# Identity products in four pauses of a mixer block's front

## The chip, the cores and the metric

The kernel is one program that runs on the 8 NeuronCores of one Trainium2 chip, each on its own data. The time is the device time of the slowest core, in microseconds (us). Each core has a matrix engine (TensorE, PE in the profile), a vector engine (DVE), a scalar engine (ACT), GpSimd (POOL), and SyncE (SP), whose queue here only issues transfers.

## The reference

Four sequences of 512 tokens with 512 features go through two blocks; each core computes 256 tokens of one of them. In words, with `c` a small conditioning vector:

```
mod = silu(c) @ wmod                       # six rows of 512: shift, scale and gate, twice
h   = layernorm(x) * (1 + ca) + sa
proj = h @ in_proj_w.T                     # gate (8192), x (8192), B and C (1024 each), dt (128)
x, B, C = silu(causal_conv4(proj part) + conv_b)
dt  = softplus(dt + dt_bias)
y   = state-space recurrence over (x, B, C, dt) + D * x      # 128 heads of 64, 8 groups
out = grouped_rmsnorm(y * silu(gate)) * norm_w @ out_w.T
x   = x + ga * out
x   = x + gb * (base product + two routed LoRA experts of layernorm(x) * (1 + cb) + sb)
```

## The kernel before

All five engines run instruction lists written out by hand; the order of calls in each engine's function is the order of the work, and semaphores tie the lists together. There is no planner. The 8 groups of heads are the outer loop. In one group (index `g`) TensorE makes ten projection blocks (`project(g, j)`: 128 channels by up to 512 tokens) and four gate blocks (`gate(T, h)`). Each float32 operand is split into a float16 high and a float16 low part, so a block is 3 products for each of 4 feature slices: 12 matmuls, all recorded at lines 480 to 482, in the helper `three`. They go in turn to three PSUM banks; a block may start only when the bank it takes over has been read (`claim_proj`, line 484 on).

A projection block is read by ACT (`tap0`, line 993, output `z`) and then by three DVE instructions (`tap`, line 1480, output `z`), which make the 4-tap convolution. The DVE also makes the low parts of weights (line 1472), and ACT their high parts (line 984), from float32 pieces of 512 KB. These pieces come through a ring of five slots named `raw` (line 326). A load may be issued only when the piece that had its slot five loads earlier is used up, and SP issues the loads strictly in order.

The front, which this case is about, does the following on TensorE (from line 721), one call after the other:

1. `turn_x(0)` to `turn_x(3)` (line 634): transposes of the four normalized token tiles, 4 transposes each, in float32, with the identity as one operand. `turn_x(1)` stands behind `turn_x(0)`; then come the column sums, then `turn_x(2)` and `turn_x(3)`.
2. `first_columns(0)` and `first_columns(1)` (line 641): 4 products each of 128x128 by one column. They sum the rows of `mod` that make the first shift and scale. The DVE prepares them (`weighted`, lines 1581 to 1588). Each frees a slot of the ring: the load of the third weight piece behind the two `mod` rows ("x", 0, 1) waits for the first one, the load of ("x", 0, 2) for the second, and the load of ("g", 0, 0, 1) is issued right behind that.
3. `project(0, 0)`, which waits slice by slice for the high and low parts of h (`hT_hi`, `hT_lo`); then `dt_product`, `project(0, 1)` (260 tokens wide), `project(0, 2)`, `gate(0, 0)`, `project(0, 3)`, `project(0, 4)`, `project(0, 5)` and so on. `project(0, 4)` takes the bank of `project(0, 2)` and waits for the third `tap` of that block.
4. Later, at the end of the front, `prefix_state(0, 0)` (line 587), the first state product of group 0.

The dt path stands between: ACT reads `dt_product`'s bank (lines 1103, 1104) behind its weight pieces in program order, and a chain of some fifteen small DVE and ACT instructions on `x_hi` (lines 1641 to 1680) follows.

`ident` is a 128x128 float32 tile, made by POOL at the start. `ybank` is a PSUM bank that nothing uses before `pre_transposes`, which comes after `project(0, 6)`.

Of the kernel before, what the change touches and what calls it, by code (L numbers as in the profile page):

```python
# [12 lines left out]
P = 128  # L13
# [85 lines left out]
def build(nc, x_in, w_in, wdt_in, conv_in, small_in, d_in, nw_in, bb_in, c_in, out):  # L99
    with ExitStack() as ctx:  # L100
        def sb(name, shape, dt=F32):
            return ctx.enter_context(nc.sbuf_tensor(name, shape, dt))

        def sem(name):
            return ctx.enter_context(nc.semaphore(name))
# [42 lines left out]
        ident = sb("ident", [P, P])  # L148
# [27 lines left out]
        def ln_part(own, k):  # L176
            return ln_bank[2 * own + k // 2][:, k % 2 * PRE:(k % 2 + 1) * PRE]

        def raw_at(*p):
            return raw[:, PIDX[p] % NR, :]  # L180
# [19 lines left out]
        sbank, ybank, obank = banks[NPB + NXB:8]  # L200
# [9 lines left out]
        const_done, ident_done, iota_done, silu_done, bn_done, mv_done, ve_done, lnr_done, xn_done, lnT_done = (  # L210
            sem(n) for n in ("const_done", "ident_done", "iota_done", "silu_done", "bn_done", "mv_done", "ve_done", "lnr_done", "xn_done", "lnT_done"))
# [40 lines left out]
        def width(j):  # L252
            return MT * P + CPAD if j == JC else L
# [35 lines left out]
        def wait_split(eng, p):  # L289
            kind = [x for x in POOLP if x[0] == p[0]]  # L290
            if p in kind:
                eng.wait_ge(lop_done[p[0]], kind.index(p) + 1)
            else:
                eng.wait_ge(lo_done[p[0]], piece_no(p) + 1 - sum(piece_no(x) < piece_no(p) for x in kind))

        def proj_bank(p):
            return proj[PPOS[p] % NPB]

        def x_bank(p):
            return xbk[XPOS[p] % NXB]  # L300
# [170 lines left out]
        def _(pe):  # L471
            mm, tr = nc.tensor.matmul, nc.tensor.transpose

            def three(out_ap, pairs, n_k, parts=None):
                for k in range(n_k):
                    if parts is not None:
                        for part in parts:
                            pe.wait_ge(part, k + 1)
                    ah, al, bh, bl = pairs(k)
                    mm(out_ap, ah, bh, start=(k == 0), stop=False)  # L480
                    mm(out_ap, ah, bl, start=False, stop=False)  # L481
                    last = mm(out_ap, al, bh, start=False, stop=(k == n_k - 1))  # L482
                return last

            def claim_proj(p):
                i = PPOS[p] - NPB
                if i >= 0:
                    q = PROJ[i]
                    if q[0] == "A":
                        pe.wait_ge(t3_done, blk_no(q[1], q[2]) + 1)  # L490
                    elif q[0] == "G":
                        pe.wait_ge(gs_done, 2 * q[1] + q[2] + 1)
# [40 lines left out]
            def project(g, j):  # L533
                p = ("A", g, j)
                claim_proj(p)
                wait_split(pe, ("x", g, j // 2))
                s, b, w = (g * NPAIR + j // 2) % NXP, j % 2, width(j)
                three(proj_bank(p)[:, 0:w], lambda k: (wx_hi[:, s, b, k, :], wx_lo[:, s, b, k, :], hT_hi[:, k, L - w:L], hT_lo[:, k, L - w:L]),
                      KT, (hlp_done, hl_done) if p == ("A", 0, 0) else None).then_inc(a_done, 1)

            def gate(T, h):
                g, m = divmod(T, MT)
                p = ("G", T, h)
                claim_proj(p)
                if m == 0:
                    for kp in range(KT // 2):
                        wait_split(pe, ("g", g, h, kp))
                u, t0 = (2 * g + h) % NWG, PRE + m * P
                three(proj_bank(p)[:, :], lambda k: (hT_hi[:, k, t0:t0 + P], hT_lo[:, k, t0:t0 + P], wg_hi[:, u, k, :], wg_lo[:, u, k, :]),
                      KT).then_inc(g_done, 1)  # L550
# [79 lines left out]
            def turn_x(t):  # L630
                pe.wait_ge(ident_done, 2)
                pe.wait_ge(xn_done, t + 1)
                for k in range(KT):
                    r = tr(ln_part(t // PT, k)[:, t % PT * P:(t % PT + 1) * P], xs[:, t, k * P:(k + 1) * P], ident[:])
                r.then_inc(lnT_done, 1)

            def sum_columns(bank, at, r):
                pe.wait_ge(const_done, 3)
                pe.wait_ge(ws_done[r], 4)
                for k in range(KT):  # L640
                    i = mm(bank[:, at + k:at + k + 1], raw_at("m", r, 0)[:, k * P:(k + 1) * P], ones[:, 0:1], start=True, stop=True)
                i.then_inc(mr_done[r], 1)

            def first_columns(r):
                sum_columns(sbank, r * KT, r)
# [6 lines left out]
            def gate_row(r):  # L652
# [2 lines left out]
                pe.wait_ge(ws_done[r], 4)  # L655
                mm(x_bank(p)[:, :], ones[:], raw_at("m", r, 0)[:, 0:D], start=True, stop=True).then_inc(mr_done[r], 1)

            def dt_product():
                pe.wait_ge(dwl_done, 1)
                three(obank[:, :], lambda k: (dtw_hi[:, k, :], dtw_lo[:, k, :], hT_hi[:, k, :], hT_lo[:, k, :]), KT, (hlp_done, hl_done)).then_inc(dtps_done, 1)  # L660
# [58 lines left out]
                mm(proj_bank(("FB", i))[:, :], f_hwT[i], f_lb, start=False, stop=True).then_inc(fo_ps, 1)  # L719

            turn_x(0)
            turn_x(1)
            first_columns(0)
            first_columns(1)
            turn_x(2)
            turn_x(3)
            project(0, 0)
            dt_product()
            project(0, 1)
            project(0, 2)  # L730
            gate(0, 0)
            project(0, 3)
            project(0, 4)
            project(0, 5)
            b_transposes(0)
# [230 lines left out]
        def _(act):  # L966
            A = nc.scalar.activation

            def split_hi(*p):
                piece_loaded(act, p)  # L970
                if p[0] == "x":
                    n = p[1] * NPAIR + p[2] - NXP
                    if n >= 0:
                        act.wait_ge(a_done, blk_no(n // NPAIR, 2 * (n % NPAIR) + 1) + 1)
                elif p[0] == "g":
                    n = 2 * p[1] + p[2] - NWG
                    if n >= 0:
                        act.wait_ge(g_done, 2 * (MT * (n // 2) + MT - 1) + n % 2 + 1)
                else:
                    wait_pos(act, op_done, MT * p[1])  # L980
                    act.wait_ge(nws_done, 1)
                parts = piece_parts(p)
                for q, (hi, _, r, scale) in enumerate(parts):
                    ins = A(hi, r, ACT.Copy, scale=scale)  # L984
                    if q == len(parts) - 1:
                        ins.then_inc(hi_done[p[0]], 1)
# [1236 lines left out]
        def _(pool):  # L2223
# [52 lines left out]
            def split_lo_0(*p):  # L2276
                pool.wait_ge(hi_done[p[0]], piece_no(p) + 1)
                parts = piece_parts(p)
                for _, _, r, scale in parts:
                    G.tensor_scalar(r, r, scale, None, ALU.mult).then_inc(lop_step[p[0]], 1)  # L2280
                n = len(parts) * [x for x in POOLP if x[0] == p[0]].index(p)
                for q, (hi, lo, r, _) in enumerate(parts):
                    pool.wait_ge(lop_step[p[0]], n + q + 1)
                    ins = G.tensor_tensor(lo, r, hi, ALU.subtract)
                    if q == len(parts) - 1:
                        ins.then_inc(lop_done[p[0]], 1)
# [226 lines left out]
```

## Time and profile before

| | |
|---|---|
| time, median of 3 runs | 589.3 us (588.91 to 589.46) |
| profiled execution: time, span of the slowest core (core 2) | 593.72 us, 591.9 us |
| busy on core 2: PE, DVE, ACT, POOL | 92%, 91%, 77%, 54% |
| instructions of PE (matmuls and as many weight loads) | 3217 |
| span of cores 0 to 7 | 585.1, 581.8, 591.9, 583.9, 585.8, 581.5, 583.7, 588.0 us |
| granted TensorE clock of cores 0 to 7, mean over the span | 0.994, 0.996, 0.984, 0.993, 0.996, 0.996, 0.996, 0.993 |

A matmul's record shows how long it took from its start to its end in the pipeline; of a stream of them, the distance between starts is what one costs. [...] Ahead of the first change of clock that the trace records, the clock column says 1.00 whatever the clock is, so in the first microseconds the distance of the starts tells more.

### The profile page before, as it was taken

How to read it: one execution, taken by the hardware profiler on the slowest of the kernel's cores; microseconds unless marked ns; L12 is line 12 of the kernel's file. 1: busy time of each engine (PE TensorE's matmuls, PEld its weight loads, DVE VectorE, ACT ScalarE, POOL GpSimd, SP SyncE). 2: the span in 40 equal slices, each digit the busy share in tenths (PEclk: the TensorE clock that was granted, in tenths of full speed). 3: DMA queues.
4: the chain of work that ended last, by engine and by line, in shares of the span. 5: the costliest groups of instructions: out<-in, count | busy, mean ns of one | idle time of the engine just before them, and what ended most of it. 6: DMA issues, size and time to landing. Idle time of an engine off the chain costs nothing.

```text
span 591.9 us, 9732 instructions; the slowest of 8 cores (581.5 to 591.9 us)
## 1 busy us (share of the span) xinstructions
PE 546.4 (92%) x3217; PEld 290.3 (49%) x3217; DVE 537.2 (91%) x779; ACT 456.5 (77%) x838; POOL 320.6 (54%) x249
## 2 busy tenths in 40 slices
PE   1777999999999999999999999999989998979786
PEld 1433554555555555545554555555545554534343
DVE  5778998999899989998999899999999999999774
ACT  1575998889789887989798979987688896658431
POOL 2226698955456535553554445555564585426831
PEclk9987999999999999999999999999989999999999
DMA  8756133556343633562255433442552542334400
GB/s 237 209 166 210 48 106 90 185 196 206 110 133 114 214 108 104 183 200 93 101 168 158 173 107 108 178 143 106 179 173 78 184 156 91 114 133 179 143 0 36
DMA packets 24369, 83.18 MB, mean 141 GB/s; under 512 B 3072, under 2 KB 3584, under 8 KB 24320
## 3 DMA queue, kind: packets, MB, share of 16 engines
q1 hardware_dynamic: 24032, 82.56, 43.1%
q8 instruction: 26, 0.43, 0.3%
q14 instruction: 23, 0.19, 0.1%
q10 hardware_dynamic: 288, 0.00, 0.0%
HBM read 81.90 MB, written 0.66 MB: 139 GB/s over the span
## 4 chain that ended last, share of the span: by engine, by line
PE 54%; DVE 26%; issue 8%; ACT 4%; POOL 4%; DMA 3%; SPq 0%; DVEq 0%; ACTq 0%; POOLq 0%
PE bank L480 14%; PE bank L481 13%; PE bank L482 13%; DVE z L1480 7%; DMA raw<-in_w 3%; DVE wo_lo L1472 3%; PE bank L566 3%; PE bank L587 3%; PE bank L601 3%; DVE dec L1523 2%; PE bank L620 2%; DVE wx_lo L1472 2%; PE bank L594 1%; DVE g_sb L1536 1%; DVE gT_lo L1545 1%
## 5 line engine op out<-in xcount | busy, mean ns | idle before, releaser
L1480 DVE SCALAR_TENSOR_TENSOR z<-bank,conv_c,z 128x511 f32<-128x511 f32 (+3 forms) x240 | 169.0, 716 | 12.8 <-ACT z L993 11.0
L480 PE MATMUL bank<-hT_hi,wx_hi 128*128 128x512 f16 (+1 forms) x320 | 120.1, 375 | 6.4 <-DVE z L1480 4.3
L481 PE MATMUL bank<-hT_lo,wx_hi 128*128 128x512 f16 (+1 forms) x320 | 119.8, 374 | 0.0
L482 PE MATMUL bank<-hT_hi,wx_lo 128*128 128x512 f16 (+1 forms) x320 | 119.7, 374 | 0.0
L2254 POOL TENSOR_TENSOR g_sb<-g_sb,yin 128x512 f32<-128x512 f32 x32 | 50.5, 1580 | 104.1 <-DVE g_sb L1536 66.9
L993 ACT ACTIVATE z<-bank,conv_c 128x512 f32<-128x512 f32 x80 | 60.3, 755 | 46.2 <-PE bank L482 46.2
L2247 POOL TENSOR_TENSOR s_lo<-dec,s_hi 128x1024 f16<-128x1024 f32 x32 | 70.2, 2192 | 25.1 <-ACT s_hi L1057 25.1
L1049 ACT ACTIVATE dec<-dec,cols 128x128 f32<-128x128 f32 x256 | 76.7, 390 | 0.2
L2229 POOL TENSOR_TENSOR x_lo<-xdt,x_hi 128x512 f16<-128x512 f32 x32 | 41.2, 1288 | 49.8 <-ACT x_hi L1031 49.8
L1472 DVE SCALAR_TENSOR_TENSOR wx_lo<-raw,wx_hi 128x1024 f16<-128x1024 f32 x40 | 51.1, 1277 | 4.1 <-ACT wx_hi L984 4.1
L480 PE MATMUL bank<-wo_hi,gT_hi 128*128 128x512 f16 x128 | 49.7, 389 | 3.6 <-DVE gT_lo L1545 3.5
L480 PE MATMUL bank<-wg_hi,hT_hi 128*128 128x512 f16 x128 | 49.3, 385 | 3.4 <-DVE z L1480 3.4
L984 ACT ACTIVATE wx_hi<-raw 128x1024 f16<-128x1024 f32 x40 | 42.0, 1052 | 12.8 <-DMA raw<-in_w 12.8
L480 PEld LDWEIGHTS bank<-hT_hi,wx_hi 128*128 128x128 f16 x320 | 31.7, 99 | 38.0 <-DVE z L1480 5.8
L2261 POOL TENSOR_TENSOR g_sb<-g_sb,sg 128x512 f32<-128x512 f32 x32 | 47.7, 1494 | 4.0 <-ACT sg L1063 3.7
L482 PE MATMUL bank<-wo_hi,gT_lo 128*128 128x512 f16 x128 | 49.7, 388 | 0.0
L481 PE MATMUL bank<-wo_lo,gT_hi 128*128 128x512 f16 x128 | 49.6, 388 | 0.0
L482 PEld LDWEIGHTS bank<-hT_hi,wx_lo 128*128 128x128 f16 x320 | 31.7, 99 | 35.8 <-issue 2.5
L481 PE MATMUL bank<-wg_lo,hT_hi 128*128 128x512 f16 x128 | 49.1, 384 | 0.0
L482 PE MATMUL bank<-wg_hi,hT_lo 128*128 128x512 f16 x128 | 49.0, 383 | 0.0
L1472 DVE SCALAR_TENSOR_TENSOR wo_lo<-raw,nw,wo_hi 128x512 f16<-128x512 f32 x56 | 48.6, 909 | 0.0
L1015 ACT ACTIVATE xc<-z 128x512 f32<-128x512 f32 x64 | 39.5, 624 | 11.6 <-DVE z L1480 11.5
(187 smaller groups left out, 1238.4 us busy)
## 6 DMA issues: line engine op xcount, KB each, us to landing
raw<-in_w SPq DMA_DIRECT2D x119, 512.0 KB, 4.7
dec<-cum_dram SPq DMA_DIRECT2D x32, 512.0 KB, 4.7
xpre<-in_x SPq DMA_DIRECT2D x4, 256.0 KB, 4.6
raw<-in_x SPq DMA_DIRECT2D x2, 256.0 KB, 3.8
out<-xc SPq DMA_DIRECT2D x2, 256.0 KB, 2.0
S<-in_wdt SPq DMA_DIRECT2D x1, 256.0 KB, 11.9
raw<-in_w SPq DMA_DIRECT2D x1, 256.0 KB, 2.5
raw<-in_bb SPq DMA_DIRECT2D x1, 256.0 KB, 3.3
```

What stands on the lines that cost most here:

```text
L480: mm(out_ap, ah, bh, start=(k == 0), stop=False)
L481: mm(out_ap, ah, bl, start=False, stop=False)
L482: last = mm(out_ap, al, bh, start=False, stop=(k == n_k - 1))
L984: ins = A(hi, r, ACT.Copy, scale=scale)
L993: A(z[:, n % 3, 0:w], proj_bank(("A", g, j))[:, 0:w], ACT.Identity, bias=conv_w(g, j, 4), scale=conv_w(g, j, 3)).then_inc(t0_done, 1)
L1049: r = A(v, v, ACT.Exp, bias=cols[:, 3 * (T % MT), c:c + 1], scale=-1.0)
L1472: ins = V.scalar_tensor_tensor(lo, r, scale, hi, op0=ALU.mult, op1=ALU.subtract)
L1480: V.scalar_tensor_tensor(zv, proj_bank(("A", g, j))[:, 0:w - s], conv_w(g, j, 3 - s), zv, op0=ALU.mult, op1=ALU.add).then_inc((t1_done, t2 ...
L2229: G.tensor_tensor(x_lo[:, g % 2, q, :], xdt[:, n % NXD, :], x_hi[:, g % 2, q, :], ALU.subtract).then_inc(xlo_done, 1)
L2247: G.tensor_tensor(s_lo[:, h, :], dec[:, u % ND, :], s_hi[:, h, :], ALU.subtract).then_inc(slo_done, 1)
L2254: G.tensor_tensor(v, v, by(yin[:, h, :], CQ), ALU.add).then_inc(add_done, 1)
L2261: G.tensor_tensor(v, v, by(sg[:, h, T % NSG, :], CQ), ALU.mult).then_inc(gm_done, 1)
```

## The change

A helper `keep_warm(n, bank)` issues `n` products of the identity by itself, 128x128 by 128 columns in float32, to the first 128 columns of a bank, each overwriting the last. Nothing reads them. It waits only for the identity to exist, which `turn_x(0)` ahead of it has already waited for. It is called four times, always with `ybank`: 11 products behind `turn_x(0)`, 4 behind `first_columns(0)`, 4 behind `turn_x(3)` and so right ahead of `project(0, 0)`, and 10 behind `project(0, 3)`. Other engines' lists and all semaphores are as before.

```diff
@@ -655,6 +655,11 @@
+            def keep_warm(n, bank):
+                pe.wait_ge(ident_done, 2)
+                for _ in range(n):
+                    mm(bank[:, 0:P], ident[:], ident[:], start=True, stop=True)
+
@@ -719,17 +724,21 @@
             turn_x(0)
+            keep_warm(11, ybank)
             turn_x(1)
             first_columns(0)
+            keep_warm(4, ybank)
             first_columns(1)
             turn_x(2)
             turn_x(3)
+            keep_warm(4, ybank)
             project(0, 0)
             dt_product()
             project(0, 1)
             project(0, 2)
             gate(0, 0)
             project(0, 3)
+            keep_warm(10, ybank)
             project(0, 4)
```

## Rows read from the trace of the kernel before

**Rows 1.** The view of the cores: span, mean granted clock.
```profile
core 2: 591.9 us, clock 0.984
core 5: 581.5 us, clock 0.996
core 7: 588.0 us, clock 0.993
```

**Rows 2.** Core 2, chain that ended last: start, duration, what.
```profile
19.90 11.52 DMA raw<-in_w
...
47.99 0.76 DVE z L1480
```

**Rows 3.** Core 2, ACT in time: start, duration, instruction, [idle before <- releaser].
```profile
31.44 1.06 ACT L984 ACTIVATE wg_hi<-raw 128x1024 f16<-128x1024 f32 x1 [2.70 <-DMA raw<-in_w]
```

**Rows 4.** Core 2, PE in time, around the third block.
```profile
45.33 0.38 PE L482 MATMUL bank<-hT_hi,wx_lo 128*128 128x512 f16 x1
48.80 0.61 PE L480 MATMUL bank<-hT_hi,wx_hi 128*128 128x512 f16 x1 [3.08 <-DVE z L1480]
...
53.89 0.63 PE L480 MATMUL bank<-hT_hi,wx_hi 128*128 128x512 f16 x1
```

**Rows 5.** Core 0, PE in time: start of project(0, 4) and first state product.
```profile
47.90 0.61 PE L480 MATMUL bank<-hT_hi,wx_hi 128*128 128x512 f16 x1 [3.09 <-DVE z L1480]
63.78 1.88 PE L587 MATMUL bank<-xpre,Btok 128*128 128x512 f32 x4
```

**Rows 6.** Core 5, PE in time: pauses, first state product, first transpose of the last block.
```profile
10.74 1.08 PE L634 MATMUL bank<-ident,xpre 128*128 128x128 f32 x4 [3.42 <-DVE xpre L1574]
...
43.72 0.63 PE L482 MATMUL bank<-hT_hi,wx_lo 128*128 128x512 f16 x1
45.90 0.39 PE L480 MATMUL bank<-hT_hi,wx_hi 128*128 128x512 f16 x1 [1.55 <-DVE z L1480]
...
60.59 1.88 PE L587 MATMUL bank<-xpre,Btok 128*128 128x512 f32 x4
...
563.50 0.60 PE L687 MATMUL bank<-ident,xpre 128*128 128x128 f32 x4
```

**Rows 7.** Core 2, PE in time: first state product, first transpose of the last block.
```profile
66.15 1.02 PE L587 MATMUL bank<-xpre,Btok 128*128 128x512 f32 x2
574.01 0.60 PE L687 MATMUL bank<-ident,xpre 128*128 128x128 f32 x4
```

**Rows 8.** Core 2, PE in time, the front up to the second block.
```profile
13.10 1.09 PE L634 MATMUL bank<-ident,xpre 128*128 128x128 f32 x4 [5.63 <-DVE xpre L1574]
14.54 1.84 PE L641 MATMUL bank<-ones,raw 128*128 128x1 f32 x8 [0.36 <-DVE raw L1588]
17.37 1.83 PE L641 MATMUL bank<-ones,raw 128*128 128x1 f32 x8 [0.99 <-DVE raw L1588]
19.07 1.95 PE L634 MATMUL bank<-ident,xpre 128*128 128x128 f32 x8
23.05 0.59 PE L480 MATMUL bank<-hT_hi,wx_hi 128*128 128x512 f16 x1 [2.04 <-DVE hT_lo L1625]
...
27.26 0.38 PE L481 MATMUL bank<-hT_lo,wx_hi 128*128 128x512 f16 x1
```

**Rows 9.** Core 2, PE in time, later: one product's distance; column sums at the high clock.
```profile
67.87 0.38 PE L580 MATMUL bank<-CT,BT 128*128 128x128 f32 x2
68.09 0.38 PE L480 MATMUL bank<-hT_hi,wx_hi 128*128 128x512 f16 x1
...
532.48 0.95 PE L641 MATMUL bank<-ones,raw 128*128 128x1 f32 x8
```

**Rows 10.** Core 2, waits of SP's queue, 0 to 60 us: in total, times, longest.
```profile
SPq L326 <- PE bank L641: 10.1, 1, 10.1
```

**Rows 11.** Core 2, table of stretches: busy by engine, clock, DMA share, GB/s.
```profile
16.00:18.00 2.00, 1.01 (x6) 0.96 (x6) 1.96 (x4) 1.06 (x1) 0.00 (x0) 1.00 0.20 76
18.00:31.00 13.00, 10.96 (x45) 6.12 (x46) 9.21 (x20) 7.79 (x16) 3.53 (x4) 1.00 0.91 228
```

## The prediction

> **What bounds the kernel now.** I read the view of the cores first. The chip's time is that of its slowest core, and one program with equal work ends between 581.5 and 591.9 us [rows 1]. So the question is what makes a core late, and whether the change takes it away on the late ones.
>
> Next I cut each span in three by two marks in the list of TensorE in order of time: the first state product and the first transpose of the last block. On core 5 they lie at 60.59 and 563.50, so the body is 502.9 us [rows 6]; on core 2 at 66.15 and 574.01, so 507.9 us [rows 7]. Core 2 is 5.6 us later at the first mark and 5.0 us longer behind it, and the rest (18 us) is equal. What is lost in the front is not caught up: both engines of the body are over 90% busy. A microsecond won on the path of the front is therefore a microsecond of the span.
>
> In the front the chain of waits of core 2 does not run over TensorE most of the time. It goes from a weight piece asked for at 19.90 and landed 11.5 us later [rows 2] to ACT, which stands idle for 2.70 us until it splits that piece at 31.44 [rows 3], then through the small dt instructions of ACT and DVE to the tap that ends at 48.75 [rows 2], and there to `project(0, 4)` [rows 4]. TensorE is on that chain in two places: ahead of the piece, where the column sums free the ring's slots, and at `project(0, 4)`.
>
> Last, the clock. [...] `project(0, 0)` on core 2 begins at the low level at 23.05 and reaches the high one at 27.26 [rows 8]; `project(0, 4)` has its first twelve matmuls in 5.09 us, from 48.80 to 53.89, behind a pause of 3.08 us [rows 4].
>
> **The change part by part.** A product of 128 columns in float32 costs 0.22 us at the high clock: the score product starts at 67.87 and the next matmul at 68.09 [rows 9]. At the low clock it is twice that, 0.44; the nearest row there is the four column sums, 1.84 us, or 0.46 each with the pipeline's end [rows 8].
>
> *Ten products behind `project(0, 3)`.* The pause is 3.08 us [rows 4] (3.08 or 3.09 on seven cores). At the high clock the products take 10 x 0.22 = 2.2 us and fit. They leave 0.9 us of idle time, and the clock did not fall in any pause so short ahead of a block here. Then `project(0, 4)` runs at the high level: 12 matmuls take 12 x 0.216 = 2.6 us instead of 5.09, and with the part of the next block 2.6 us are won on core 2. The marks give the same: from the start of `project(0, 4)` to the first state product core 2 needs 17.35 us [rows 4, 7], core 5, at the high clock, 14.69 [rows 6], difference 2.66. Core 0 needs 15.88 [rows 5], so 1.2 are to be won; cores 3 and 6 lose 1.6 each by the same subtraction, and cores 1, 4, 5 and 7 nothing. Mean 0.9 us; bounds 0 and 2.6. Since a core that is late is more often one that lost here, I take 1.1 us for the slowest core. On core 5 the pause is only 1.55 us [rows 6], so the products would push `project(0, 4)` back by 2.2 - 1.55 = 0.65 us, but it is the fastest core.
>
> *Eleven products behind `turn_x(0)`.* At the low clock they take 11 x 0.43 to 0.44, some 4.8 us. The pause is 5.63 on core 2 [rows 8] and only 3.42 on core 5 [rows 6], where `turn_x(1)` comes up to 1.4 us later; there 2.4 us of idle time follow ahead of the column sums, so it costs nothing. What it may bring: in the first projection the clock rose 4.2 us after the matmuls began [rows 8], and on the eight cores after 2.5 to 4.6 us, so it should rise within these products. If it is still high at 14.54, `first_columns(0)` takes 0.95 us [rows 9] instead of 1.84. The load of ("x", 0, 1) is issued only then (SP's queue waits for line 641 once, 10.1 us [rows 10]), the transfer engines run dry meanwhile (20% busy from 16 to 18 us) and are 91% busy from 18 to 31 [rows 11]. A queue that is full behind a hole moves forward as a whole, so the piece that ACT waits for at 31.44 lands 0.9 us earlier, and with it the chain up to 48.75. Worth 0.9 us if the clock holds, 0 if not.
>
> The trace speaks against relying on this. From 17.37 to 21.02 TensorE goes through column sums and eight transposes nearly without a gap, and the first projection still starts low, on all eight cores [rows 8]. [...]
>
> *Four products behind `first_columns(0)`.* The pause is 0.99 us. At the high clock they take 0.88 and cost nothing. At the low clock they take 1.75, so `first_columns(1)` starts 0.76 us later, and with it shift and scale, h and `project(0, 0)`. On core 2 ACT's idle 2.70 us [rows 3] hide that; without that cover, as on a core whose piece lands early, it costs the whole 0.76. I take 0.
>
> *Four products ahead of `project(0, 0)`.* They fit into 2.04 us at either clock. If `project(0, 0)` then runs high it ends at about 25.8 instead of 27.7 (its last slice of h is there only at 25.0). Behind it ACT waits for the piece at 31.42 anyway, so 0 on the late cores. Bounds for these four: 0 and -1.3, the time that ACT of core 5 waits for that block.
>
> *The fixed cost:* 29 products and weight loads, no transfer, no new wait on anything unfinished, a bank that nobody reads.
>
> Sum: 1.1 + 0.9 = 2.0 us, less 0.1 for the cores where the second term fails. For the profiled execution: core 2 591.9 - 2.6 - 0.9 = 588.4, core 7 (no loss at `project(0, 4)`) 588.0 - 0.9 = 587.1; with the 1.8 us around the span 593.7 becomes about 590.2. That execution was 4.4 us above the median of the runs, because core 2 lost in the front and twice more; so for the median the average terms count: 589.3 - 1.9 = 587.4 us.
>
> **The rivals.**
>
> *Only the ten products pay.* [...] Then 589.3 - 1.1 = 588.2 us. Chance 0.22.
>
> *The slowest core is late for another reason.* Cores 2 and 7 are 5.0 and 4 us longer in the body, by low clock at about 430 to 440 and 550 to 560; a front won on other cores moves nothing. Against it: the body's loss adds to the front's, so the front's gain comes through unless its core had none. Or the identity, 128 ones in 16,384 values, does not hold the clock at all. Both give 589.3 us, with 0.76 at most on top. Chance 0.22.
>
> *Slower: the ten overrun their pause.* If the clock is low when they are issued, they take 4.4 us in 3.08, and `project(0, 4)` starts 1.3 us later, on the chain: 590.6 us. It decides from a mean of 0.31 us per product (3.08 / 10), that is where the clock is low for half of them. For it: the 3.4 us pause ahead of `gate(0, 0)` is left as it is, and on core 5 `project(0, 3)` ran low to its last record at 43.72 [rows 6]. Against it: on the other seven cores that block ran high. Chance 0.10.
>
> *Everything pays on the slowest core*, as worked out for core 2: 589.3 - 3.5 = 585.8 us. Chance 0.08.
>
> **How the numbers follow.** The forecast, 587.4 us, has the remaining 0.38. A measurement of this kernel can tell 0.2%, or 1.2 us, from no change, so faster means below 588.1: nearly all of the forecast (0.36), all of the last case (0.08), four tenths of the first rival (0.09), and a little of the second (0.03), 0.56. Slower means above 590.5: half of the slower rival and a little of the second, 0.08. The same has 0.36. The range takes 585.7, the full gain, to 590.0, no gain with the 0.76.
>
> **What would show it.** `project(0, 4)` at 0.216 us per matmul on all cores, and 14.7 us from its start to the first state product; a pause ahead of it still near 3 us with 2.2 of products in it. The column sums at 14.5 in 0.95 us, and ACT's split of the late piece near 30.5. The body stays at 503 us on cores without a low stretch. The prediction is wrong if the clock is low at the column sums (0.9 lost), if the ten products are seen 0.44 apart, or if low stretches in the body become more or fewer.

## The result and the profile after

The changed kernel takes 587.67 us in the median of its 20 runs, the kernel before 589.89 us in 20 runs beside them. The ratio is 0.9958, with a 95% interval from 0.9945 to 0.9971: 2.2 to 2.5 us faster, clear of the 0.2% that can be told from no change. Four of these 40 runs, one of the changed kernel and three of the one before, fell into a slower state and took 628 us or more; the ratio leaves them out. The forecast was 587.4 us, 1.9 below the 589.3 known when it was made, a ratio of 0.9968.

The profiled execution took 587.17 us. Its eight spans, from the view of the cores:

```profile
core 0: 585.4 us, clock 0.985
core 1: 582.3 us, clock 0.984
core 2: 581.4 us, clock 0.994
core 3: 584.0 us, clock 0.990
core 4: 584.6 us, clock 0.988
core 5: 583.2 us, clock 0.987
core 6: 585.1 us, clock 0.987
core 7: 581.7 us, clock 0.991
```

Against [rows 1] the slowest core is no longer one that lies far off the others. The mean clock is lower than before and says little: before, the records of the first 27 us showed 1.00 while the engine ran at the low level, now the first change of clock comes earlier and the stretches behind it count.

Since one execution is a poor sample, I measured marks on all eight cores of each profile (a 512-column matmul counts as low when its starts are 0.427 us apart and as high at 0.216, the forecast's figure; on core 2 of before the first is the distance from 49.20 to 53.89, under a granted clock of 0.50 from 48 to 54, the second that from 54.87 to 55.95, and from 60 to 66 the granted clock is 1.00). All are means over the eight cores, worked out from the lists in order of time:

| us | before | changed | difference |
|---|---|---|---|
| first column sums, duration | 1.84 | 1.24 | -0.60 |
| second column sums, start | 17.05 | 17.50 | +0.45 |
| ACT splits the second half of the first gate piece (below: the split) | 30.18 | 29.36 | -0.82 |
| end of the tap that `project(0, 4)` waits for | 47.48 | 46.65 | -0.83 |
| from there to the start of `project(0, 4)` | 0.05 | 0.51 | +0.46 |
| from there to the first state product | 15.56 | 14.59 | -0.97 |
| first state product | 63.10 | 61.74 | -1.36 |
| body, up to the first transpose of the last block | 504.17 | 503.58 | -0.59 |

The front gives 1.36 us, as the sum of two gains and one loss. The body's difference is not the change's: before, two cores had low stretches there and needed 507.9 and 506.8 us for the body; here three had one each and needed 504.4 to 504.7. The split's difference is not clear in one profile either, since the cores scatter and the standard error of a mean of eight is 0.4 to 0.5 us. The experiments make it clear.

The first gain, on core 2 of the changed kernel, PE in order of time:

```profile
9.49 3.88 PE L661 MATMUL bank<-ident 128*128 128x128 f32 x22
13.20 0.60 PE L634 MATMUL bank<-ident,xpre 128*128 128x128 f32 x4
14.09 1.02 PE L641 MATMUL bank<-ones,raw 128*128 128x1 f32 x8 [0.29 <-DVE raw L1597]
14.98 1.14 PE L661 MATMUL bank<-ident 128*128 128x128 f32 x8
17.43 1.02 PE L641 MATMUL bank<-ones,raw 128*128 128x1 f32 x8 [1.32 <-DVE raw L1597]
18.32 1.38 PE L634 MATMUL bank<-ident,xpre 128*128 128x128 f32 x8
19.49 1.92 PE L661 MATMUL bank<-ident 128*128 128x128 f32 x8
22.11 0.48 PE L480 MATMUL bank<-hT_hi,wx_hi 128*128 128x512 f16 x1 [0.70 <-DVE hT_lo L1634]
```

L661 are the identity products, two records each. The eleven take 3.88 us; their records start 0.21 us apart up to 12.05 and 0.11 apart from 12.20 on: the clock rises within them. The transposes behind them take 0.60 instead of 1.09 us and the first sums 1.02 instead of 1.84 [rows 8]. The next load is then issued at about 15.1. The hole in the transfers is gone (table of stretches, same core, same columns as [rows 11]):

```profile
16.00:18.00 2.00, 0.68 (x8) 0.60 (x6) 1.96 (x4) 0.99 (x1) 0.00 (x0) 1.00 1.01 349
18.00:28.00 10.00, 8.74 (x44) 5.16 (x44) 8.59 (x20) 7.74 (x17) 2.71 (x4) 0.83 0.91 249
```

The transfer engines are fully busy from 16 to 18 us, at 349 GB/s instead of 76, and as busy behind it as before.

On core 0, the slowest one, the same places look otherwise:

```profile
14.57 1.70 PE L641 MATMUL bank<-ones,raw 128*128 128x1 f32 x8 [1.99 <-DVE raw L1597]
16.14 2.05 PE L661 MATMUL bank<-ident 128*128 128x128 f32 x8
17.98 1.71 PE L641 MATMUL bank<-ones,raw 128*128 128x1 f32 x8
...
45.80 0.38 PE L482 MATMUL bank<-hT_hi,wx_lo 128*128 128x512 f16 x1
46.01 2.39 PE L661 MATMUL bank<-ident 128*128 128x128 f32 x20
48.24 0.38 PE L480 MATMUL bank<-hT_hi,wx_hi 128*128 128x512 f16 x1
62.80 1.45 PE L587 MATMUL bank<-xpre,Btok 128*128 128x512 f32 x3
```

The clock had fallen again at 14.57, so the sums are slow, and the four products stand full between the two sums, with no idle time on either side. Later the ten stand full between the two projections. Their tap was ready before they were done, in DVE's list of core 0:

```profile
45.21 2.31 DVE L1489 SCALAR_TENSOR_TENSOR z<-bank,conv_c,z 128x511 f32<-128x511 f32 x3
```

It ends at 47.52 and `project(0, 4)` starts at 48.24. From there to the state product at 62.80 it is 14.56 us, where core 2 needed 17.35 [rows 4, 7]. Its chain of waits names both places as links, which no chain through a harmless filler would do:

```profile
16.27 1.92 PE bank L661 x8
18.19 1.51 PE bank L641 x8
...
20.09 10.11 DMA raw<-in_w
...
46.17 2.23 PE bank L661 x20
```

On core 3, where `project(0, 3)` ran high, the ten fit and 0.85 us are left:

```profile
44.01 2.39 PE L661 MATMUL bank<-ident 128*128 128x128 f32 x20
47.25 0.39 PE L480 MATMUL bank<-hT_hi,wx_hi 128*128 128x512 f16 x1 [0.85 <-DVE z L1489]
```

### The profile page after: what moved, and what is told of

Read it like the earlier page. It is cut to its first block, busy times and chain, and to the rows that moved or that the text cites. A ratio compares the mean times of both kernels' runs of the same rounds, so it can differ in the third digit from the quotient of the medians.

```text
span 585.4 us, 9848 instructions; the slowest of 8 cores (581.4 to 585.4 us)
## 1 busy us (share of the span) xinstructions
PE 549.6 (94%) x3275; PEld 298.3 (51%) x3275; DVE 536.5 (92%) x779; ACT 456.0 (78%) x838; POOL 322.0 (55%) x249
## 4 chain that ended last, share of the span: by engine, by line
PE 55%; DVE 21%; issue 7%; POOL 6%; ACT 5%; DMA 5%; SPq 0%; DVEq 0%; ACTq 0%; POOLq 0%
PE bank L480 14%; PE bank L482 14%; PE bank L481 14%; DVE z L1489 5%; DMA raw<-in_w 5%; DVE wo_lo L1481 3%; PE bank L566 3%; PE bank L587 3%; PE bank L601 3%; DVE dec L1532 2%; POOL raw L2289 2%; PE bank L620 2%; ACT dec L1058 2%; PE bank L594 1%; DVE wg_lo L1481 1%
## 5 line engine op out<-in xcount | busy, mean ns | idle before, releaser
L480 PE MATMUL bank<-hT_hi,wx_hi 128*128 128x512 f16 (+1 forms) x320 | 118.9, 371 | 3.3 <-DVE z L1489 3.0
L481 PEld LDWEIGHTS bank<-hT_lo,wx_hi 128*128 128x128 f16 x320 | 31.5, 99 | 30.1 <-issue 2.1
```

## The experiments

Each was run beside the kernel before on the same chip; the three groups (the first four; the next four; the rest, whose last one was measured alone) were measured at different times, so each is compared with its own runs of before. `A / B / C / D / E` in a row's name are the numbers of products behind `turn_x(0)`, between the column sums, ahead of `project(0, 0)`, ahead of `project(0, 3)` and behind it. The last two columns come from all executions of a kernel, 6 to 11, against 8 to 29 of before: how much earlier the mean core and the slowest core end. The standard error of the mean core's difference is 0.2 to 0.4. These two columns are empty for the change itself, for which the spans of the kernel before in the same runs are missing; e5 stands for it. The other columns are means over eight cores of one profile.

| kernel | first sums | first sums to the split | overrun ahead of `project(0, 4)` | from its start to the state product | cores with low matmuls in it | ratio, 95% interval | mean core | slowest core |
|---|---|---|---|---|---|---|---|---|
| before | 1.84 | 15.96 | 0.05 | 15.56 | 4 | | | |
| changed, 11/4/4/0/10 | 1.24 | 15.07 | 0.51 | 14.59 | 0 | 0.9958 (0.9945-0.9971) | | |
| e1, 0/0/0/0/10 | 1.84 | 15.84 | 0.39 | 14.63 | 0 | 0.9968 (0.9948-0.9988) | -1.03 | -1.85 |
| e2, 11/4/4/0/0 | 1.30 | 14.88 | 0.06 | 15.96 | 6 | 0.9960 (0.9946-0.9975) | -1.58 | -2.15 |
| e3, 11/0/0/0/0 | 1.08 | 15.01 | 0.05 | 15.42 | 4 | 0.9983 (0.9962-1.0003) | -1.30 | -1.40 |
| e4, 11/0/4/0/10 | 1.22 | 14.49 | 0.51 | 14.59 | 0 | 0.9967 (0.9949-0.9985) | -2.15 | -1.81 |
| e5, the change again | 1.32 | 14.43 | 0.36 | 14.62 | 0 | 0.9959 (0.9937-0.9981) | -1.68 | -2.14 |
| e6, 11/4/4/8/10 | 1.02 | 14.51 | 0.18 | 14.68 | 0 | 0.9949 (0.9927-0.9972) | -2.07 | -2.41 |
| e7, ten as transposes | 1.12 | 14.66 | 0.21 | 14.66 | 0 | 0.9966 (0.9936-0.9995) | -2.04 | -2.06 |
| e8, and 12 in the body | 1.01 | 14.56 | 0.14 | 14.68 | 0 | 0.9961 (0.9928-0.9994) | -2.07 | -2.41 |
| e9, eleven as transposes, alone | 1.28 | 14.87 | 0.05 | 15.60 | 4 | 0.9975 (0.9955-0.9995) | -0.55 | -1.17 |
| e10, 11/0/4/8/10 | 1.20 | 15.13 | 0.32 | 14.66 | 0 | 0.9967 (0.9950-0.9984) | -1.59 | -2.04 |
| e11, 11/4/4/0/7 | 1.42 | 13.81 | 0.05 | 14.69 | 0 | 0.9960 (0.9942-0.9978) | -1.88 | -2.57 |
| e12, 11/4/4/0/7 and 12 in the body | 1.29 | 14.39 | 0.05 | 14.69 | 0 | 0.9944 (0.9928-0.9960) | -2.01 | -3.10 |

The intervals of the ratios overlap nearly all; what tells these kernels apart is the marks.

Over all the profiles the two effects are plain. The split came 15.90 us behind the start of the first sums in the mean of the 16 cores with nothing behind `turn_x(0)` (before and e1). In the other twelve profiles it came 14.42 us behind on the 72 cores whose sums took less than 1.3 us, and 15.31 on the 19 whose sums took more than 1.6 (standard errors 0.14 and 0.21). And of the 22 cores that had the full pause of 3.08 us ahead of `project(0, 4)` with nothing in it (before, e2, e3, e9), 18 had low matmuls in that block; of the 41 that had the full pause with a filler in it, none.

### The ten alone, and the front alone

```diff
 e1: keep_warm(10, ybank) behind project(0, 3) only
-            keep_warm(11, ybank)
-            keep_warm(4, ybank)
-            keep_warm(4, ybank)
 e2: the other three only
-            keep_warm(10, ybank)
```

Expected of e1: 

> Only the ten products behind project(0, 3) stand; the nineteen earlier ones are left out. My theory (the change's gain is the sum of two: the weight piece lands earlier, and project(0, 4) runs at the high clock): the column sums stay at 1.84 us and ACT's second gate split near 30.2 us, mean of the cores; project(0, 4) runs high on all cores, 14.6 us from its start to the first state product against 15.6 in the mean of before. First state product 62.2 us in the mean of the cores (63.1 before, 61.7 changed), time ratio about 0.9985. Rival (the front products are what keeps project(0, 4) high, and the ten do nothing): four of eight cores still have low matmuls in project(0, 4), first state product 63.1 to 63.5, ratio 1.000.

Expected of e2: 

> The three front calls stand (11, 4, 4), the ten are left out. Theory A (with the front products the low stretch falls into project(0, 3), so project(0, 4) would run high without the ten, which only overrun their shortened pause, by 0.46 us in the mean): project(0, 4) starts 0.05 us behind the tap that it waits for, needs 14.7 us to the first state product, which comes at 61.4 in the mean of the cores, 0.3 to 0.4 earlier than with the ten; ratio 0.995. Rival B (the ten are needed): some cores turn low in project(0, 4) as before, 15.6 us from there to the state product, which comes at 62.3 or later; ratio 0.998.

e1: the column sums stay at 1.84 us, no core has a low matmul in `project(0, 4)`, 14.63 us from its start to the state product. The mechanism of my theory holds; the ratio, 0.9968, is better than the 0.9985 expected. The state product comes at 62.7, not 62.2: on four cores `project(0, 3)` ran low and the ten overran. So this overrun does not come from the front products; the fall of the clock lies ahead of `project(0, 3)` or ahead of `project(0, 4)` as chance has it, and one core in eight with a low `project(0, 3)` in the profile of before [rows 6] was a small sample of that.

e2: theory A fell, rival B holds. Without the ten six of eight cores have low matmuls in `project(0, 4)`: six of the seven that have the full pause. The eighth has a low `project(0, 3)` and a pause of 1.49 us. Core 4 of e2, PE in order of time:

```profile
45.41 0.61 PE L480 MATMUL bank<-hT_hi,wx_hi 128*128 128x512 f16 x1 [3.09 <-DVE z L1488]
...
50.50 0.63 PE L480 MATMUL bank<-hT_hi,wx_hi 128*128 128x512 f16 x1
62.83 1.88 PE L587 MATMUL bank<-xpre,Btok 128*128 128x512 f32 x4
```

Twelve matmuls in 5.09 us and 17.42 to the state product, just the loss of [rows 4]. By the marks the ten are needed, and the split of the weight piece is 1.1 us nearer to the sums without them. In the marks the two gains are separate. In the time they do not add: e1 makes the slowest core 1.85 us earlier, e2 2.15, and both together, as e5 shows, 2.14. The ratio of e2, 0.9960 where rival B had 0.998, is that of the change. So the time shows that the ten alone bring something (e1, mean core 1.03 us, standard error 0.21) and that the front products bring something, and does not show what the ten add to them.

### The eleven alone, and the change without the four between the sums

```diff
 e3
             keep_warm(11, ybank)
-            keep_warm(4, ybank)      # three calls out: 4, 4 and 10
 e4
             first_columns(0)
-            keep_warm(4, ybank)
             first_columns(1)
```

Expected of e3: 

> Only the eleven products behind turn_x(0) stand. Theory (the piece lands earlier because the first column sums run high): first column sums 1.0 to 1.3 us on most cores, ACT's second gate split near 29.4 in the mean of the cores (30.2 before), and since nothing stands between the two column sums, the second ones start at 17.05 as before and not 17.5; project(0, 0) runs low again for 6 to 11 of its matmuls. First state product near 62.3 if project(0, 4) has low matmuls as before. Rival (the earlier piece came from chance in the transfers or from the later calls): the split stays at 30.0 to 30.4 and the state product near 63.1.

Expected of e4: 

> All of the change but the four products between the two column sums (11, 0, 4, 10 stand). Theory (those four mostly run low and only push the second sums back by 0.45 us, which ACT's wait for the weight piece covers on late cores): second column sums at 17.05 instead of 17.5, project(0, 0) at about 22.7, the first state product within 0.2 us of the change's 61.7 in the mean of the cores, ratio to before 0.996. Rival (the four hold the clock up for what follows): project(0, 0) starts low with 4 or more low matmuls on most cores, dt_product starts 0.4 us later, and the state product comes at 62.2 or later.

e3 shows the first gain by itself: sums in 1.02 us on six cores, 1.16 and 1.38 on two, and the split 15.01 us behind their start instead of 15.96. `project(0, 0)` runs low again (9 of its matmuls in the mean) and the first state product comes as expected all the same. The expected 17.05 for the second sums can't be read: their data came at 17.59 in the mean in this execution. The state product came at 62.3. The time interval includes 1, so of this gain alone only the marks are shown.

e4: `project(0, 0)` has low matmuls on four cores only, at most three of them, 1 in the mean, so the four between the sums are not what gives it the high clock; the four ahead of it are, for without both (e3) it ran low. State product 61.54 against 61.74. The mean core is 2.15 us earlier, as good as any, but the slowest gains no more than with them (1.81 against 2.14). What the four cost is real (+0.45 us at the second sums) and mostly hidden.

### The change again, and eight more ahead of `project(0, 3)`

```diff
 e6
             gate(0, 0)
+            keep_warm(8, ybank)
             project(0, 3)
             keep_warm(10, ybank)
             project(0, 4)
```

Expected of e5, the unchanged copy: 

> The changed kernel again, on the chip of the three others of this group. Theory (the low stretch sits in project(0, 3) on most cores, and there the ten overrun the shortened pause): first state product at 61.5 to 62.0 us in the mean of the cores; on cores with low matmuls in project(0, 3), project(0, 4) starts 0.6 to 0.7 us behind the tap it waits for, on the others 0.05; 14.6 us from there to the state product on every core; no low matmul in project(0, 4). Rival (the profile of the first measurement was a lucky one): some cores have low matmuls in project(0, 4) again, and the mean of the state product lies above 62.3. Ratio 0.996.

Expected of e6: 

> The change and eight more products right ahead of project(0, 3), 1.76 us in a pause of 2.4. Theory (low matmuls in project(0, 3) shorten the pause that the ten stand in, and that costs 0.46 us in the mean): project(0, 3) has no low matmul unless the clock fell ahead of gate(0, 0), the ten fit into 3.1 us again, project(0, 4) starts 0.05 us behind its tap on all cores, and the state product comes at 61.3, 0.4 earlier than in the change. Where gate(0, 0) itself runs low, the eight overrun a pause of 0.7 us by 1.0, which the 3.1 behind absorbs to within 0.2. Rival (the clock falls there whatever is put into the pause, or the eight push project(0, 3) back as much as they save): state product at 61.7 or later. Ratio 0.995 against 0.996.

e5: the picture of the first profile repeats. Four cores have a low `project(0, 3)` and start `project(0, 4)` 0.55 to 0.73 us behind the tap, the four others 0.05; no low matmul in `project(0, 4)`. (The state product came at 60.93, earlier than expected; the ratio, 0.9959, is the first one again.)

e6: no core has a low matmul in `project(0, 3)`, and seven start `project(0, 4)` at 0.05. The exception is core 2, where all twelve matmuls of `gate(0, 0)` were low:

```profile
37.28 0.61 PE L480 MATMUL bank<-wg_hi,hT_hi 128*128 128x512 f16 x1 [3.54 <-DVE z L1490]
42.38 2.27 PE L661 MATMUL bank<-ident 128*128 128x128 f32 x16
47.08 2.40 PE L661 MATMUL bank<-ident 128*128 128x128 f32 x20
```

There the eight and the ten both overrun, by 1.08 us together, where I had expected 0.2. The mean overrun is 0.18 instead of 0.36 to 0.51. The clock does hold in that pause, so the first half of the rival falls. The second half, that nothing is saved, does not: from the start of the first sums to the state product it is 46.71 us, in the change 47.45 and 46.72 (e5), and in the time the difference from the change is within the noise.

### Transposes instead of products

```diff
+            def turn_ident(n, bank):
+                for _ in range(n):
+                    tr(bank[:, 0:P], ident[:], ident[:])
 e7
-            keep_warm(10, ybank)
+            turn_ident(20, ybank)
 e9: this call alone, the other three calls left out
-            keep_warm(11, ybank)
+            turn_ident(22, ybank)
```

Expected of e7: 

> The change with the ten products replaced by twenty transposes of the identity, one of which takes half a product's time: as long, with the engine as busy in the records. [...]

Expected of e9: 

> Only the first call stands, and its eleven products are replaced by 22 transposes of the identity (the same time); nothing else of the change is in. The run before showed that 20 transposes in the pause ahead of project(0, 4) hold a high clock. [...] Rival (transposes of a stream this dense raise the clock as products do): first column sums 1.0 to 1.3 us on at least five cores, as with the eleven products, and 47.8 us to the state product; ratio 0.998.

Both times I had expected less of the transposes than of the products, and both times the runs showed otherwise. In e7 six cores had a high `project(0, 3)` and so the full pause, the pause in which six of seven cores of e2 lost the clock. None did. Core 2 of e7 (L665 are the transposes):

```profile
43.68 2.35 PE L665 MATMUL bank<-ident 128*128 128x128 f32 x20
46.93 0.39 PE L480 MATMUL bank<-hT_hi,wx_hi 128*128 128x512 f16 x1 [0.91 <-DVE z L1493]
```

In e9 the clock rose as well, from transposes alone. Core 0 of e9:

```profile
7.68 4.90 PE L665 MATMUL bank<-ident 128*128 128x128 f32 x22
13.41 0.63 PE L634 MATMUL bank<-ident,xpre 128*128 128x128 f32 x4 [0.83 <-DVE xpre L1584]
14.86 1.02 PE L641 MATMUL bank<-ones,raw 128*128 128x1 f32 x8 [0.82 <-DVE raw L1598]
```

The four transposes behind the 22 took 0.60 to 0.63 us on seven cores, against 1.08 to 1.09 for the same four before. On the eighth, core 5, the 22 themselves took only 3.97 us, and then the clock fell in a wait of 2.31. So the clock rose on all eight. Five cores still had it at the sums (1.02 us) and one for a part of them (1.43). From the sums to the state product it is 47.84 us, as the rival had it (47.8). In these two runs transposes hold the clock (2.35 us of them in a pause of 3.1, on six cores) and raise it (3.96 to 4.90 us of them, on eight).

### Filling two pauses of the body, and fewer products in the front

The low stretches of the body that made core 2 and core 7 late began, in the profiles of before, of the change and of e1 to e4, near 431 and between 551 and 560 us, in 4 and 14 of 48 spans; that is on 15 of the 48. In both places TensorE waits for `gT_lo`, 1.94 us near 551, and near 431 2.0 us on the cores whose clock fell there and 1.25 on the seven other cores of before.

```diff
 e8
+            def keep_warm_late(n, T):
+                wait_pos(pe, acc_done, T)
+                keep_warm(n, obank)
+            keep_warm_late(6, 10)
             prefix_transposes(6, 0)
             out_product(10)
 ...
             gate(15, 1)
+            keep_warm_late(6, 14)
             out_product(14)
```

Expected of e8: 

> The change and two more calls of six products far behind the front, into obank: ahead of prefix_transposes(6, 0) (a pause of 2.0 us near 431) and ahead of out_product(14) (a pause of 1.95 us near 551). Theory (low stretches in the body begin in these two pauses on one core in three and cost 1.5 to 5 us each, and the slowest core is nearly always one of those): the body, from the first state product to the first transpose of the last block, is 502.6 to 503.4 us on all eight cores, no low clock from 80 to 565 us, and the slowest core ends 1.5 to 2 us earlier than in the change: ratio 0.992 to 0.993. Rival (the drops move to the next pause, such as the one of 1.6 us ahead of out_product(15), or come from transfers): bodies above 504 us on two or more cores as before, ratio 0.996.

No core of e8 fell to the low level near 431 or 551. By itself that could be luck, for e3 and e6 had no such core either with nothing in the body. With e12 it is none of 16 spans, against 26 of 96 in the twelve profiles without the two calls. Core 2 of e8:

```profile
551.54 1.50 PE L661 MATMUL bank<-ident 128*128 128x128 f32 x12
553.65 0.39 PE L480 MATMUL bank<-wo_hi,gT_hi 128*128 128x512 f16 x1 [0.61 <-DVE gT_lo L1560]
```

But the bodies were 502.6 to 506.0 us, 504.3 in the mean, as in the change (503.6, and 504.2 in e5), and the ratio was 0.9961. Four cores had a short stretch at another clock, in pairs (4 and 5 near 132 us, 6 and 7 near 532), and e5, where nothing was put into the body, has the same two stretches with the pairs exchanged (6 and 7 near 132 us, 4 and 5 near 532). Table of stretches, core 4 of e8:

```profile
132.00:134.00 2.00, 2.00 (x12) 1.21 (x11) 2.00 (x5) 1.58 (x4) 1.96 (x1) 0.89 0.72 279
134.00:136.00 2.00, 2.00 (x10) 0.80 (x8) 1.96 (x4) 2.00 (x5) 2.00 (x3) 0.81 1.04 412
136.00:138.00 2.00, 2.00 (x9) 1.14 (x8) 0.74 (x2) 1.69 (x3) 2.00 (x3) 0.84 0.96 371
```

The granted level is 0.81; the other two values are means of slices that it covers in part. TensorE is busy all through, so no pause of it stands here that a filler could take. What lowers the clock was not tested. Expected 0.992 to 0.993, so the theory was wrong: the drops near 431 and 551 are gone and the bodies are no shorter, as its rival had it.

Then two attempts to give back what the change wastes, e10 and e11, and the better one with the body's calls, e12:

```diff
 e10
             first_columns(0)
-            keep_warm(4, ybank)
 ...
+            keep_warm(8, ybank)
             project(0, 3)
 e11, and e12 with the two calls of e8
-            keep_warm(10, ybank)
+            keep_warm(7, ybank)
```

Expected of e10: 

> The change without the four between the column sums and with eight more ahead of project(0, 3): (11, 0, 4, 8, 10). Theory (each of the two edits gives back what the change wasted: 0.45 us of the second column sums and 0.46 us of overrun ahead of project(0, 4), of which the first is partly hidden): second column sums start within 2.9 us of the first, no low matmul in project(0, 3) unless gate(0, 0) runs low, project(0, 4) starts 0.05 us behind its tap on six or more cores; 46.5 us from the first column sums to the state product in the mean (before 48.9, the change 46.7 to 47.5). Time 0.994 to 0.995, against 0.996 of the change. Rival (what is won on early cores does not reach the slowest one): the mean core is 2.2 to 2.5 us earlier but the ratio stays at 0.996.

Expected of e11: 

> The change with seven products instead of ten behind project(0, 3), 1.54 us instead of 2.2. Theory (the overrun is arithmetic): on cores with a low project(0, 3), project(0, 4) starts 0.05 us behind its tap instead of 0.6 to 0.7; on cores where it ran high, 1.5 us of idle time are left in the pause and the clock still holds, so no low matmul in project(0, 4). Mean core as in the kernel with eight more ahead of project(0, 3), ratio 0.995. Rival (seven don't hold it): some of the cores whose project(0, 3) ran high have 6 to 13 low matmuls in project(0, 4), 16 us from its start to the state product, and the mean core is no earlier than in the change.

Expected of e12: 

> Both edits that looked best: seven products instead of ten behind project(0, 3), and the two calls of six in the body. Theory (both gains are real and add): project(0, 4) starts 0.05 us behind its tap on all cores and has no low matmul, no core's clock falls to the low level near 431 or 551, mean core 2.1 to 2.4 us earlier than before (change: 1.7), time ratio 0.9950 to 0.9960. Rival (the body's calls bring nothing for the slowest core, since other short stretches of low clock take their place): ratio 0.9960 to 0.9970 and bodies above 504 us on two or more cores in the profile.

e10 brought no more than the change: 47.39 us from the first sums to the state product, where 46.5 was expected. In its profile `gate(0, 0)` ran low on six cores, `project(0, 3)` was pushed back by the eight on those, and on two of them `project(0, 4)` came 1 us late. The edit depends on where the fall lies.

e11 is the cleaner one. All eight cores start `project(0, 4)` 0.05 to 0.06 us behind the tap, with a low `project(0, 3)` (six) or a high one (two), and none has a low matmul there. Core 0 of e11 has the full pause and holds the clock with half of it filled:

```profile
42.06 1.72 PE L661 MATMUL bank<-ident 128*128 128x128 f32 x14
45.31 0.39 PE L480 MATMUL bank<-hT_hi,wx_hi 128*128 128x512 f16 x1 [1.53 <-DVE z L1489]
```

That the overrun goes with the number of products is therefore shown; six cores of e12 with the full pause held the clock too. The time moved by less than can be told: 0.9960.

e12 has the best ratio of all, 0.9944 (0.9928 to 0.9960), and the slowest core is 3.10 us earlier than before against 2.14 in e5. Its median is 586.77 us. It comes from six runs, eight of before beside them. No core of its profile has a low stretch behind the front, yet four bodies are above 504 us, with no low clock to explain them; its rival had foreseen such bodies, though not the ratio. It beats the kernel before clearly; that it beats the change is likely and not shown, for their intervals overlap.

## Why the prediction was right, and which steps were not

**The bound and the method.** The step from a later first state product to a later end held: in the changed kernel the bodies without a low stretch are 502.6 to 504.1 us, near the 502.8 to 503.7 of before, and what the front won is in the span. That time is set by the slowest of eight cores with chance in their clocks held as well, and average terms came nearer to the median than the 3.5 of core 2. But that the sum came out so close is in part luck. Its terms were 1.1, 0.9 and -0.1, in all 1.9; the marks gave 0.97, 0.83 and -0.46, in all 1.34, and the time moved by 2.2 to 2.5. The slowest core gains more than the mean one: 2.14 against 1.68 us in e5, 1.85 against 1.03 in e1. The prediction allowed 0.2 for that. This surplus made up for the overrun that it had left out; what it comes from, beyond the rarer losses on single cores, no run here takes apart.

**Ten products.** The gain was put at a mean of 0.9 us over the cores, and 0.97 was measured; e2 and e1 show it from both sides. Of the 0.97, 0.86 is the clock (14.70 us to the state product where the ten fit). The rest is not: cores that overran need 14.55 from their later start, so 0.15 of an overrun comes back by the state product. The step that failed is the cost. I read one core with a short pause [rows 6] and left the 0.65 us out of the sum, since that core was fast. In the changed profile six cores overran, by 0.55 to 0.72 us each, 0.46 in the mean: nearly half of the gain was given back. It is the slower rival in another form: not that the ten run low, but that the block ahead of them does, ends later and leaves less of the pause. I had put the rival's condition at the products' own clock; on all cores but one, whose ten took 2.80 us, they ran high.

**Eleven products.** Right in mechanism, and in size as far as the scatter lets one tell. Sums 1.24 us in the mean (0.95 was forecast where the clock holds; 1.02 is what those cores show), the split 0.82 us earlier, 0.9 forecast. e3 isolates it, and in the profiles with a filler there the split is 0.89 us nearer to the sums on cores where these took less than 1.3 us than on cores where they took more than 1.6. The clock was high at the sums, or for most of them, on six cores of eight; the forecast counted on that and took 0.1 us off for the others. That the clock had fallen by the sums on two cores is one of its own signs of being wrong, and cost those two the gain.

**The argument from transposes** was wrong. I took the low start of the first projection behind sums and transposes [rows 8] for a sign that the clock would have fallen by the column sums, and by it gave a rival 0.22. No run shows transposes as the cause of a low clock: 22 of them in e9 raised it on eight cores, and 20 in e7 held it on the six with the full pause. What kept the clock low from 17.37 to 21.02 is then open: half of that time went to products of one column, and no run had those alone.

**Four between the sums.** Put at 0 with a bound of 0.76; they ran low for a part or all on six cores, and pushed the second sums back by 0.45 in the mean. Hidden mostly, as forecast, but on core 0 the chain goes through them.

**Four ahead of `project(0, 0)`.** As forecast, the projection ran high (1 low matmul in the mean against 8). That this wins nothing on late cores was argued from ACT's wait for the piece, and no run left these four out alone.

**The body** was the ground of the rival by which a front won on other cores moves nothing. The runs speak against it: in eleven of the twelve the slowest core gains as much as the mean one or more (e4 is the exception). But the body still decides which core is the slowest, and I had no way from one profile to see how often its low stretches come; six profiles show them on 15 of 48 spans, and the twelve without fillers in the body on 26 of 96.

## What to carry to other kernels

The filler products paid where the clock fell in a pause and the block behind it was on the path (0.97 us by the marks, from `project(0, 4)` to the state product), so first find the blocks whose matmuls run at double distance (0.427 us instead of 0.216) and then look which of them anybody waits for. Size a filler to the shortest pause that occurs on any core, not to the usual one: seven products held the clock on all eight cores that had the full pause, in two profiles, and never stood in the way. And read such effects from marks on all cores of several executions; a low `project(0, 3)`, which one core in eight showed in the first profile, stood on four of eight in e1.

## What the runs showed that I had not expected

- Transposes of a float32 identity raise TensorE's clock (22 of them, 3.96 to 4.90 us, on all eight cores) and hold it (20, 2.35 us, on all six cores with the full pause).
- Where the fall of the clock lies among three neighbouring pauses changes from execution to execution: `gate(0, 0)` all high and `project(0, 3)` low, or the other way round, on the same core of the same code. On core 3 of the changed kernel `gate(0, 0)` was low from 36.57 to 39.90 us and `project(0, 3)` all high; on core 3 of e5 the gate was all high and `project(0, 3)` low from 39.61 on.
- Filling the pauses of the front did not take the fall away from the later ones. With the front filled and the ten left out, six cores ran low in `project(0, 4)`, against four of before; whether it moved there or came by chance, one profile of each can't tell.
- Short stretches at a granted clock of 0.81, 3.5 to 4.9 us long, came over pairs of cores at the same time on both, those near 132 us in the midst of full work.
